# An expert's up product with its weights stationary, its result written already transposed

## The diff under test

The weights become the stationary operand of `up`, in four products (two halves of the hidden width by two halves of the row width), so that the product leaves PSUM with the hidden width across partitions, which is what `down` reads. `turn_hidden` and the buffer `h_sb` are gone. ScalarE copies each tile's expert weights (128x352) by a register into one of two fixed places, `w1_now`, from which `up` reads; it applies Silu to 88x256 instead of 128x176. The copy of the transposed rows moves to VectorE, in place of its copy of the hidden values. The step of the pipeline is now `rows` of t, `up` of t-1, `down` of t-2.

```diff
--- before.py
+++ after.py
@@ -243,7 +243,7 @@
         y_sb = sb("y_sb", [P, YRING, D])
 
         xgT = xnT
-        h_sb = sb("h_sb", [P, 2, HID])
+        w1_now = sb("w1_now", [P, 2, KC * HID])
         hT = xn[0:HH, :, 0:2 * P]
 
 
@@ -263,7 +263,6 @@
         ps_down = [ps_n, ps_d]
 
         ps_xT = [ps_t[:, 0:D], ps_q[:, 0:D]]
-        ps_h = [ps_n[:, 0:HID], ps_d[:, 0:HID]]
         ps_hT = [ps_kv[0:HH, 0:2 * P], ps_kv[0:HH, 512:512 + 2 * P]]
         ps_y = [ps_g[:, 0:D], ps_o[:, 0:D]]
 
@@ -345,9 +344,8 @@
         s_xg = [sem(f"rows_gathered_{u}") for u in range(RING)]
         s_xT_ps = sem("rows_transposed")
         s_xT = sem("rowsT_ready")
-        s_h_ps = sem("hidden_done")
-        s_h = sem("hidden_ready")
-        s_hT_ps = sem("hidden_transposed")
+        s_w1_now = sem("up_weights_in_place")
+        s_hT_ps = sem("hiddenT_done")
         s_hT = sem("hiddenT_ready")
         s_y_ps = sem("expert_done")
         s_y = sem("expert_rows_ready")
@@ -679,26 +677,30 @@
             shared_out(3)
 
 
-            def rows(it, u):
+            act.wait_ge(s_table, 1)
+
+            def up_weights(it, u):
+
                 t, _, _ = spot(it, u)
-
-                act.wait_ge(s_xT_ps, t + 1)
-                nc.scalar.copy(xgT[:, u % 2, :], ps_xT[u % 2]).then_inc(s_xT, 1)
+                if not isinstance(t, int) or t >= 2:
+                    act.wait_ge(s_hT_ps, t - 1)
+                e = act.value_load(tile_expert[0:1, bass.ds(t, 1)], min_val=0, max_val=E - 1)
+                nc.scalar.copy(w1_now[:, u % 2, :], w1_sb[:, bass.ds(e * (KC * HID), KC * HID)]).then_inc(s_w1_now, 1)
 
             def hidden(it, u):
                 t, _, _ = spot(it, u)
-                act.wait_ge(s_h_ps, t + 1)
+                act.wait_ge(s_hT_ps, t + 1)
                 if not isinstance(t, int) or t >= 2:
-                    act.wait_ge(s_hT_ps, t - 1)
-                nc.scalar.activation(h_sb[:, u % 2, :], ps_h[u % 2], ACT.Silu).then_inc(s_h, 1)
+                    act.wait_ge(s_y_ps, t - 1)
+                nc.scalar.activation(hT[:, u % 2, :], ps_hT[u % 2], ACT.Silu).then_inc(s_hT, 1)
 
             for u in range(SKIP, U):
-                rows(0, u)
+                up_weights(0, u)
                 if u > SKIP:
                     hidden(0, u - 1)
             with act.Fori(1, NB) as it:
                 for u in range(U):
-                    rows(it, u)
+                    up_weights(it, u)
                     hidden(it, u - 1)
             hidden(NB, -1)
 
@@ -1058,11 +1060,13 @@
                 V.tensor_tensor(x2_all[:, tiles, :], x_all[:, tiles, :], x2_all[:, tiles, :], ALU.add).then_inc(s_shared, 1)
 
 
-            def hidden(it, u):
+            def rows(it, u):
                 t, _, _ = spot(it, u)
 
-                dve.wait_ge(s_hT_ps, t + 1)
-                V.tensor_copy(hT[:, u % 2, :], ps_hT[u % 2]).then_inc(s_hT, 1)
+                dve.wait_ge(s_xT_ps, t + 1)
+                if not isinstance(t, int) or t >= 2:
+                    dve.wait_ge(s_hT_ps, t - 1)
+                V.tensor_copy(xgT[:, u % 2, :], ps_xT[u % 2]).then_inc(s_xT, 1)
 
             def weighted(it, u):
                 t, slot, _ = spot(it, u)
@@ -1072,17 +1076,15 @@
                 dve.wait_ge(s_y_ps, t + 1)
                 V.tensor_scalar(y_sb[:, y_slot, :], ps_y[u % 2], xg[:, slot, D + 1:D + 2], None, ALU.mult).then_inc(s_y, 1)
 
-            for u in range(SKIP + 2, U):
-                hidden(0, u - 2)
-                if u >= SKIP + 3:
-                    weighted(0, u - 3)
+            for u in range(SKIP, U):
+                rows(0, u)
+                if u >= SKIP + 2:
+                    weighted(0, u - 2)
             with dve.Fori(1, NB) as it:
                 for u in range(U):
-                    hidden(it, u - 2)
-                    weighted(it, u - 3)
-            for u in range(-2, 0):
-                hidden(NB, u)
-                weighted(NB, u - 1)
+                    rows(it, u)
+                    weighted(it, u - 2)
+            weighted(NB, -2)
             weighted(NB, -1)
 
 
@@ -1343,21 +1345,16 @@
                     last = nc.tensor.transpose(ps_xT[u % 2][:, k * P:(k + 1) * P], xg[:, slot, k * P:(k + 1) * P], ident)
                 last.then_inc(s_xT_ps, 1)
 
-            def up(it, u, e):
+            def up(it, u):
                 t, _, _ = spot(it, u)
 
+                pe.wait_ge(s_w1_now, t + 1)
                 pe.wait_ge(s_xT, t + 1)
-                for k in range(KC):
-                    last = mm(ps_h[u % 2], xgT[:, u % 2, k * P:(k + 1) * P],
-                              w1_sb[:, bass.ds(e * (KC * HID) + k * HID, HID)], start=(k == 0), stop=(k == KC - 1))
-                last.then_inc(s_h_ps, 1)
-
-            def turn_hidden(it, u):
-                t, _, _ = spot(it, u)
-
-                pe.wait_ge(s_h, t + 1)
                 for h in range(2):
-                    last = nc.tensor.transpose(ps_hT[u % 2][:, h * P:(h + 1) * P], h_sb[:, u % 2, h * HH:(h + 1) * HH], ident)
+                    for k in range(KC):
+                        at = k * HID + h * HH
+                        last = mm(ps_hT[u % 2][:, h * P:(h + 1) * P], w1_now[:, u % 2, at:at + HH],
+                                  xgT[:, u % 2, k * P:(k + 1) * P], start=(k == 0), stop=(k == KC - 1))
                 last.then_inc(s_hT_ps, 1)
 
             def down(it, u, e):
@@ -1374,30 +1371,28 @@
                 return pe.value_load(tile_expert[0:1, bass.ds(t, 1)], min_val=0, max_val=E - 1)
 
 
-            kept = [pe.alloc_register(f"expert_{n}_back") for n in range(1, 4)]
+            kept = [pe.alloc_register(f"expert_{n}_back") for n in range(1, 3)]
 
             def run(it, us, e):
 
                 for u in us:
                     t, _, _ = spot(it, u)
-                    there = [not isinstance(t, int) or 0 <= t - n < TILES for n in range(4)]
+                    there = [not isinstance(t, int) or 0 <= t - n < TILES for n in range(3)]
                     if there[0]:
                         rows(it, u)
                     if there[1]:
-                        up(it, u - 1, e[u - 1])
-                    if there[2]:
-                        turn_hidden(it, u - 2)
+                        up(it, u - 1)
                     if there[0]:
                         e[u] = expert_of(t)
-                    if there[3]:
-                        down(it, u - 3, e[u - 3])
+                    if there[2]:
+                        down(it, u - 2, e[u - 2])
 
             def keep(e):
-                for n in range(1, 4):
+                for n in range(1, 3):
                     pe.reg_mov(kept[n - 1], e[U - n])
 
             def recall():
-                return {-n: pe.snap(kept[n - 1], min_val=0, max_val=E - 1) for n in range(1, 4)}
+                return {-n: pe.snap(kept[n - 1], min_val=0, max_val=E - 1) for n in range(1, 3)}
 
             pe.wait_ge(s_table, 1)
             pe.wait_ge(s_base, 2 * (N // SG))
@@ -1408,7 +1403,7 @@
                 e = recall()
                 run(it, range(U), e)
                 keep(e)
-            run(NB, range(3), recall())
+            run(NB, range(2), recall())
 
 
 # ---- launch: one core; inputs and outputs as the reference has them ----
```

## What the kernel has to compute

```python
tw, ti = jax.lax.top_k(masked, K)                      # K = 2
tw = tw / (tw.sum(axis=-1, keepdims=True) + 1e-20)
combine = jnp.zeros((N, E)).at[jnp.arange(N)[:, None], ti].add(tw)
out = shared
for e in range(E):                                     # E = 16
    out = out + combine[:, e:e + 1] * (jax.nn.silu(xf @ w1[e]) @ w2[e])
```

## The kernel as it stood

| | |
|---|---|
| time, median of 3 | 273.25 us (272.91 to 274.6) |
| profiled execution: its own time, its span | 273.18 us, 271.3 us |
| stretch of the 47 tiles on TensorE | about 164.8 to 257.3 us |
| busy in 200 to 220 us: PE, DVE, ACT, POOL | 20.00, 9.53, 7.29, 9.83 us |
| granted TensorE clock, 163 to 170 us and 170 to 256 us | 0.54 and 1.00 |
| ScalarE copy of the rows, 128x256 | 0.37 us |
| ScalarE Silu of the hidden values, 128x176 | 0.32 us |
| VectorE copy of the transposed hidden values, 88x256 | 0.42 us |
| VectorE scaling of the result, 128x256 | 0.48 us |

### Profiler output for the unedited kernel

One profiled execution on the slowest core, in us unless ns is written; L12 is line 12 of the kernel. 1 busy time (PEld: TensorE's weight loads), 2 busy tenths in 40 slices (PEclk: granted clock), 3 DMA queues, 4 the chain that ended last, 5 costly groups with the idle time before them and its releaser, 6 DMA issues.

```text
span 271.3 us, 5013 instructions
## 1 busy us (share of the span) xinstructions
PE 232.8 (86%) x1332; PEld 194.0 (72%) x1333; DVE 172.3 (63%) x475; ACT 91.3 (34%) x205; POOL 121.4 (45%) x124
## 2 busy tenths in 40 slices
PE   0879999998887947998899798999999999999900
PEld 0366998997876936954755676989999898989700
DVE  1984779789999796588849311444444444444594
ACT  1053362533331510717421423334333333334100
POOL 0644453543433371456757600354554545454520
PEclk9999999999997997999779755999999999999975
DMA  6891430504040550112228924554444443314978
GB/s 225 265 273 44 138 114 31 147 13 132 15 133 0 169 182 1 41 60 79 97 79 226 253 71 123 149 158 117 129 136 118 128 123 110 108 52 139 307 244 297
DMA packets 33567, 35.44 MB, mean 131 GB/s; under 512 B 4566, under 2 KB 31112, under 8 KB 33547
## 3 DMA queue, kind: packets, MB, share of 16 engines
q1 hardware_dynamic: 26768, 24.45, 31.0%
q0 software_dynamic: 3792, 8.43, 9.3%
q10 hardware_dynamic: 2987, 2.32, 3.1%
HBM read 22.41 MB, written 14.73 MB: 137 GB/s over the span
## 4 chain that ended last, share of the span: by engine, by line
PE 58%; issue 15%; DVE 13%; POOL 6%; DMA 3%; ACTq 2%; ACT 1%; POOLq 0%; DVEq 0%; SPq 0%
PE ps_nd L1351 11%; PE ps_o L1369 8%; PE ps_g L1369 7%; PE ps_nd L1304 7%; PE ps_kv L1360 4%; PE ps_kv L1119 4%; PE ps_kv L1130 3%; DMA wkv_sb<-in_wkvT 2%; PE ps_q L1343 2%; POOL ctx_lo L475 2%; DVE x_all L1096 2%; PE ps_t L1343 2%; POOL xnT_lo L475 2%; POOL ctx_hi L472 2%; PE ps_o L1182 1%
## 5 line engine op out<-in xcount | busy, mean ns | idle before, releaser
L546 POOL DMA_INDIRECT expert_out<-y_sb,xg x47 | 46.4, 988 | 58.5 <-DVE y_sb L1073 57.9
L519 POOL DMA_INDIRECT sent_rows<-pay,slot_u x32 | 32.1, 1002 | 17.3 <-issue 8.3
L1351 PE MATMUL ps_nd<-w_sb,xnT 128*128 x188 | 37.0, 321 | 0.0
L1065 DVE COPY xn<-ps_kv 88x256 f32<-88x256 f32 x47 | 19.8, 421 | 26.0 <-PE ps_kv L1360 26.0
L1351 PEld LDWEIGHTS ps_nd<-w_sb,xnT 128*128 128x128 f32 x188 | 29.3, 196 | 0.1
L1369 PE MATMUL ps_o<-w_sb,xn 88*128 x96 | 24.9, 381 | 0.0
L1304 PE MATMUL ps_nd<-w_sb,kv_space 88*128 88x256 f32 x64 | 23.1, 543 | 1.4 <-ACT early L647 1.4
L1369 PE MATMUL ps_g<-w_sb,xn 88*128 x92 | 23.7, 379 | 0.0
L1304 PEld LDWEIGHTS ps_nd<-w_sb,kv_space 88*128 88x128 f32 x64 | 17.5, 276 | 6.2 <-issue 2.3
L693 ACT ACTIVATE h_sb<-ps_nd 128x176 f32<-128x176 f32 x47 | 14.9, 317 | 13.3 <-PE ps_nd L1351 13.3
L1073 DVE TENSOR_SCALAR y_sb<-ps_o,xg 128x256 f32<-128x256 f32 x24 | 11.6, 484 | 12.2 <-PE ps_o L1369 12.2
(11 more groups left out here) (171 smaller groups left out, 508.9 us busy)
## 6 DMA issues: line engine op xcount, KB each, us to landing
xg<-sent_rows SPq DMA_DIRECT2D x47, 129.0 KB, 2.1
w_sb<-in_w SPq DMA_DIRECT2D x32, 176.0 KB
early<-expert_out SPq DMA_DIRECT2D x16, 256.0 KB, 4.5
ctx_sb<-in_ctxT SPq DMA_DIRECT2D x8, 256.0 KB, 2.7
out_x<-x_all SPq DMA_DIRECT2D x8, 256.0 KB, 2.8
sent_rows<-pad_row SPq DMA_DIRECT2D x11, 129.0 KB, 4.1
early<-in_x SPq DMA_DIRECT2D x1, 1280.0 KB, 14.7
sent_rows<-pad_row ACTq DMA_DIRECT2D x6, 129.0 KB, 4.0
```

The lines of the kernel that those rows point to most:

```text
L519: pool.indirect_dma_start(sent_rows, bass.IndirectOffsetOnAxis(ap=slot_u[:, k, b:b + 1], axis=0), row, None).then_inc(s_sent[k][chunk], 16)
L546: pool.indirect_dma_start(expert_out, bass.IndirectOffsetOnAxis(ap=xg[:, t % RING, D:D + 1].bitcast(U32), axis=0), y_sb[:, t % YRING, :], ...
L1065: V.tensor_copy(hT[:, u % 2, :], ps_hT[u % 2]).then_inc(s_hT, 1)
L1351: last = mm(ps_h[u % 2], xgT[:, u % 2, k * P:(k + 1) * P], w1_sb[:, bass.ds(e * (KC * HID) + k * HID, HID)], start=(k == 0), stop=(k == KC ...
```

## Timing with the edit

The kernel now needs 0.89% more time.

The changed kernel takes 274.70 us against 272.11 us before (medians of 20 runs each, interleaved); the ratio is 1.0089, with a 95% interval of 1.0058 to 1.0121, that is 2.4 us more (1.6 to 3.3). A second comparison, 12 runs against 23, gave 274.42 against 271.28 us, a ratio of 1.0110 (1.0076 to 1.0144), about 3.0 us more. The profiled execution took 274.86 us, with a span of 273.0 us.

A forecast was written before the change was run, and what follows sets the result against it. The prediction took TensorE, busy without a gap, to bound the tiles. It summed 273.25 + 2.3 (longer steps) - 0.2 (shorter drain) to about 275.3 us, with a range of 273.4 to 277.6 us.

The forecast's parts named there:

- The step: One tile's period on TensorE: 0.22 + 0.87 + 0.86 = 1.95 us, 0.05 more than before; 2.3 us more over 47 tiles.
- the saved transposes: TensorE's transposes of the hidden values, in each tile: the change removes them, 0.22 us.
- The drain: End of the tile pipeline: one stage less leaves out some waiting, about 0.2 us saved.
- ScalarE and VectorE: Work moved in the tiles, hidden: ScalarE's copy about 0.5 us, Silu about 0.37; VectorE 0.48 and about 0.4.
- The fast rival: Up product: eight matmuls in 0.76 us, step 1.84, kernel 270.3 us; chance 0.05 for faster by over 1%.
- The slow rival: Tiles: late ScalarE read and copy, TensorE waits some tenths each step, over 280 us; 0.35 for slower by over 1%.

## Review

### Why the prediction was right

The forecast was 275.3 us, from 273.25 us, that is 2.05 us more by two terms, a longer step and a shorter drain, with the work moved to other engines put at nothing; the change measured 2.4 us more (1.6 to 3.3), and about 3.0 us (2.1 to 3.9) in a second comparison. Whether the kernel is slower by less or by more than 1% these runs do not settle. That the forecast lies only 0.6 us from the measured 274.70 us is in part luck: its base, the median of three runs, was 1.1 us above the 272.11 us of twenty, and its growth was somewhat too small. The main cause of the outcome: TensorE has no gap in the tiles, and the change makes it stream more columns in each. Its step went from 1.906 to 1.960 us, over distances of some 40 steps, which is 2.6 us over the 47 tiles. With the up product cut to 120 of its 128 columns, which is as many streamed columns as before the change, and everything else of the change in place, the step was 1.913 us and the kernel took 1.0004 times (0.9957 to 1.0052) as long as before.

- **The step.** The prediction counted 0.22 us for the transposes of the rows, 0.87 for the up product and 0.86 for the down product, 1.95 us in all, 0.05 more than before. Measured were 0.22, 0.87 and 0.87, 1.96 us, and 0.054 more over long distances. The 0.87 came from a group of 136-column products elsewhere in the kernel, with a load of stationary data for each, and fitted. In columns: a recorded matmul of the up product, in a run with 96 of the 128 columns streamed and in the changed kernel itself, held TensorE for 0.66 / 8 = 0.083 and 0.87 / 8 = 0.109 us, 0.82 ns for each column, which is two clocks at 2.4 GHz (the granted clock is 1.00 in these stretches). Each recorded matmul thus streams its columns twice, and the step was (2 x 128 + 4 x 176 + 2 x 128 + 4 x 256) x 2 = 4480 column times and is (2 x 128 + 8 x 128 + 4 x 256) x 2 = 4608. The 128 more are 0.053 us. The columns alone give 1.867 and 1.920 us; the step is 0.04 us longer in both kernels, a part that the change left as it was. The Trainium skill, in "FP8 and Floating Point Precision", section TensorE Precision Notes, counts four passes for a true FP32 product. The trace agrees: two records for each product, and 8 columns fewer in each of eight records took 0.82 us in place of 0.87, where two passes for each record would take off 0.053.
- **Why the saved transposes did not pay.** The transposes of the hidden values had held TensorE for 0.22 us a tile. But with the weights stationary the hidden width of 176 no longer streams; the 128 rows stream instead, once for each 88-wide half and each half of the row width. That is 512 columns in place of 352 in the up product. Each of the 160 more is streamed four times, twice in each of the two records of its product: 0.27 us.
- **The drain.** One stage less was to save 0.2 us at the end. Before, the last down product started 1.00 us after the one ahead of it (255.21 to 256.21 us), after the change 0.86 us later (257.15 to 258.01), so it started 0.14 us earlier. Its four matmuls then lasted 1.12 us before and 1.03 us after, 0.09 us less, so the drain saved about 0.23 us in all. The prediction read the size of this term from no row; that it came out close is luck. The sum by measured terms is 47 x 0.0544 - 0.23 = 2.3 us, well inside the interval.
- **ScalarE and VectorE.** The prediction put the weight copy at about 0.5 us, the Silu at about 0.37, and both out of the way. Measured were 0.485 and 0.380 us, and ScalarE still waited 0.77 us in each step for the up product. Without the copy, with expert 0's weights read in place, the step stayed at 1.960 us, and the kernel took 1.0145 times (1.0055 to 1.0234) as long as before. With the swap of the two copies alone, made in the kernel before, the step was 1.906 us; that kernel took 1.0057 (1.0011 to 1.0103) in a first timing and 0.9980 (0.9934 to 1.0027) in a second, longer one, so no cost of the swap is shown.
- **The fast rival.** The smaller stationary block might have let the eight matmuls follow each other in 0.76 us. They took 0.87 us with 128 columns, 0.82 with 120 and 0.66 with 96: the pace is set by the columns that are streamed, which the smaller block does not reduce. The Trainium skill, in "TensorE: Matmul & The Clock Gate", section LDWEIGHTS, gives a load of P columns P / 1.2 ns, an estimate of 73 ns for 88 columns. The trace agrees as far as the pace goes: even with 96 columns a matmul with its own load followed each 0.083 us, so loads set no pace of 0.10 us. The records of these loads last 157 ns each in the mean and overlap one another, so they do not show the load's own time.
- **The slow rival.** Had ScalarE's read of the expert's number and its copy come late, TensorE would have waited in each step, for over 280 us in all. In both profiles of the changed kernel the trace lists no wait of TensorE between 172 and 250 us.

### What to carry to other kernels

Where TensorE has no gap, choose the stationary operand by counting streamed columns, the transposes among them. Here a tile has 128 rows, a hidden width of 176 in two halves, and two blocks of the row width. With the weights stationary the up product streams 2 x 2 x 128 = 512 columns. With the rows stationary it streams 2 x 176 = 352, and the transposes 2 x 128 = 256 more, which count half, because a transpose has one record in place of a product's two: 480 in all. So taking the transposes away was a loss of 0.05 us a tile. Work moved between engines that had been busy for less than half of the step cost nothing measurable here, and gained nothing either. Where the whole time of a kernel spreads by more than what is looked for, the distance between rows some 40 steps apart in one trace gives the step to a few thousandths of a microsecond.

### What the runs showed of the hardware that was not expected

The same instructions ahead of the tiles run in two ways. In three of the eight profiles (the kernel before, the changed kernel's second, the run with 96 columns) TensorE's clock is at 0.50 under the shared expert's last products and the tiles begin between 164.3 and 165.4 us. In the other five it is at 1.00 there, falls to 0.50 after TensorE has stood still for some 3 us, and the tiles begin between 161.1 and 163.1 us. The first tiles run at the low clock either way, until 166.5 to 170 us. The traces have one thing that goes with the difference in all eight: the pause of TensorE ahead of the third group of the shared expert's second products, where it waits for ScalarE. It lasted 1.41, 1.65 and 1.78 us in the three, and 0.94 to 1.07 us in the five. In the three the clock fell to 0.50 some 0.9 to 1.3 us after TensorE had resumed, and stayed there under some 10 us of products without a gap. No run isolates this, so that the longer pause is the cause is not shown. The two ways make single spans of these kernels unfit for a comparison by a few microseconds: the kernel before with only its two copies swapped had a profiled span of 269.0 us, against 271.3 us in the profile without the swap, although in its timing its median was 1.7 us above.

With 96 of the 128 columns streamed in the changed kernel's up product, the down product behind it, unchanged, held TensorE for 0.89 us in place of 0.87, and the step fell by 0.187 us in place of 0.213. One reading is that the down product's first load of 128 stationary columns no longer fits under the last matmul of the up product, which lasts 96 x 2 / 2.4 = 80 ns; its loads begin 0.08 us ahead of its matmuls there and 0.10 us in the changed kernel. By the rule of the LDWEIGHTS section of "TensorE: Matmul & The Clock Gate" in the Trainium skill such a load is 107 ns, an estimate that leaves 27 ns in the open. The records of these loads last 190 ns each in the mean and overlap, so the trace does not give the load's own time. No run isolates this.
